# Row minimum of a graph attention stack: one fused operation against a scaling and a reduction over pairs, with new instruction orders

**Profile.** One profiled execution on the slowest core, in us unless ns is written; L12 is line 12 of the kernel. 1 busy time (PEld: TensorE's weight loads), 2 busy tenths in 40 slices (PEclk: granted clock), 3 DMA queues, 4 the chain that ended last, 5 costly groups with the idle time before them and its releaser, 6 DMA issues.

```text
span 243.0 us, 5530 instructions; the slowest of 8 cores (241.0 to 243.0 us)
## 1 busy us (share of the span) xinstructions
PE 227.3 (94%) x1585; PEld 150.4 (62%) x1585; DVE 208.0 (86%) x742; ACT 191.1 (79%) x533; POOL 152.2 (63%) x170
## 2 busy tenths in 40 slices
PE   7999889998999799999999998999998999999992
PEld 2695347686787577779788675475443544546571
DVE  1569999999999999999858878969986888999785
ACT  3459999999999889998995785979854755677660
POOL 3339788799889567894766658365353473424551
PEclk9999999999999999999999999999999999999999
DMA  5996200000000000000002002021134242200104
GB/s 146 238 253 188 80 0 3 3 0 4 1 3 0 0 5 0 0 3 1 4 0 43 4 0 46 0 43 26 22 64 70 43 86 43 46 0 3 43 16 119
DMA packets 23536, 10.03 MB, mean 41 GB/s; under 512 B 13393, under 2 KB 22865, under 8 KB 23506
## 3 DMA queue, kind: packets, MB, share of 16 engines
q1 hardware_dynamic: 21378, 8.62, 14.8%
q10 hardware_dynamic: 2128, 1.05, 1.4%
HBM read 5.47 MB, written 1.05 MB: 27 GB/s over the span
## 4 chain that ended last, share of the span: by engine, by line
PE 45%; POOL 19%; DVE 19%; issue 9%; DMA 3%; DVEq 1%; ACT 1%; SPq 1%; POOLq 0%; ACTq 0%
PE banks L522 9%; PE banks L524 9%; PE banks L523 9%; POOL prob L1155 5%; PE banks L658 5%; POOL ln_rstd_t L1103 3%; PE banks L772 3%; DVE logit L1350 2%; PE banks L647 2%; DMA first_sb<-in_first 2%; DMA nat<-hs_lo 2%; POOL l_mask_t L1128 2%; DVE ln_stats_t L1274 2%; POOL k_rows L1166 1%; PE banks L700 1%
## 5 line engine op out<-in xcount | busy, mean ns | idle before, releaser
L927 ACT ACTIVATE prob<-prob,negmax 128x128 f32<-128x128 f32 x128 | 49.4, 395 | 0.1
L1204 POOL TENSOR_TENSOR hs_lo<-hs,hs_hi 128x512 f16<-128x512 f32 x17 | 20.3, 1194 | 36.7 <-DVE hs_hi L1541 24.2
L1155 POOL TENSOR_TENSOR prob<-prob,rowinv 128x512 f32<-128x512 f32 x31 | 32.6, 1066 | 13.5 <-DVE rowinv L1374 13.4
L658 PE MATMUL banks<-u_t,probT 128*128 128x128 f32 x256 | 31.2, 276 | 0.0
L658 PEld LDWEIGHTS banks<-u_t,probT 128*128 128x128 f32 x256 | 30.3, 192 | 0.9
L1350 DVE CUSTOM_DVE_ANT_0 logit<-banks,l_mask_t 128x128 f32<-128x128 f32 x128 | 28.2, 286 | 1.0 <-PE banks L626 0.5
L927 ACT ACTIVATION_READ_ACCUMULATOR prob<-prob,negmax 128x1 f32 x128 | 24.9, 195 | 0.0
L522 PE MATMUL banks<-agg_hi_t,wih_hi 128*128 128x512 f16 (+1 forms) x63 | 23.2, 369 | 0.2 <-DVE agg_lo_t L1471 0.2
L523 PE MATMUL banks<-hs_lo,whh_hi 128*128 128x512 f16 (+1 forms) x63 | 23.2, 369 | 0.0
L524 PE MATMUL banks<-hs_hi,whh_lo 128*128 128x512 f16 (+1 forms) x63 | 23.2, 369 | 0.0
L522 PE MATMUL banks<-hs_hi,whh_hi 128*128 128x512 f16 (+1 forms) x63 | 23.2, 369 | 0.0
(11 more groups left out here) (211 smaller groups left out, 655.5 us busy)
## 6 DMA issues: line engine op xcount, KB each, us to landing
xw<-in_x SPq DMA_DIRECT2D x4, 256.0 KB, 7.5
adj_in<-in_adj SPq DMA_DIRECT2D x4, 256.0 KB, 7.5
out<-xw ACTq DMA_DIRECT2D x3, 256.0 KB, 2.5
weight_sb<-in_weight SPq DMA_DIRECT2D x1, 589.5 KB, 8.9
fc_sb<-in_fc SPq DMA_DIRECT2D x2, 256.0 KB, 4.2
fc_sb<-in_fc SPq DMA_DIRECT2D x1, 512.0 KB, 7.4
gru_sb<-in_gru SPq DMA_DIRECT2D x1, 512.0 KB, 9.9
out<-xw ACTq DMA_DIRECT2D x2, 128.0 KB, 2.5
```

Of the source, the lines that this page charges most:

```text
L658: last = mm(bank_of(st)[:, 0:D], probT[:, b % RPT, cols(h)], u_t[:, b % RU, cols(h)], start=(h == 0), stop=(h == HEADS - 1))
L927: a.activation(prob[:, b % RP, cols(h)], prob[:, b % RP, cols(h)], ACT.Exp, scale=sign, bias=negmax[:, b % RP, h:h + 1], accum_out=rowsum[ ...
L1155: p.tensor_tensor(four(prob[:, b % RP, c]), four(prob[:, b % RP, c]), rowinv[:, b % RP, 4 * half:4 * half + 4].unsqueeze(2) .broadcast_to( ...
L1204: p.tensor_tensor(hs_lo[:, g, :], hs[:, g, :], hs_hi[:, g, :], ALU.subtract)\
```

**Old kernel.**

- time, median of 3 runs: 244.41 us (244.33 to 244.98)
- the profiled execution's own time: 244.8 us
- its span on the slowest core: 243.0 us (cores 241.0 to 243.0)
- TensorE matmul busy: 227.3 us, 94%
- VectorE busy: 208.0 us, 86%
- ScalarE busy: 191.1 us, 79%
- GpSimd busy: 152.2 us, 63%
- granted TensorE clock, mean: 0.998

**Computes.**

```python
h = jnp.maximum(_layernorm(x, axis=-1), 0.0)
# layer 0: attention with 8 heads
feat_proj = (h @ fc_w + fc_b).reshape(bs, n, HEADS, dim).transpose(0, 2, 1, 3)
q = feat_proj @ q_w + q_b
k = feat_proj @ k_w + k_b
logits = q + jnp.swapaxes(k, -1, -2)
masked = logits + (1.0 - adj[:, None]) * -1e9
masked = jax.nn.leaky_relu(masked, negative_slope=0.01)
attn = jax.nn.softmax(masked, axis=-1)
out = (attn @ feat_proj).transpose(0, 2, 1, 3).reshape(bs, n, HEADS * dim)
x = x + sigmoid(out @ fp_w + fp_b + h)
# layer 1: attention with one head, layer 2: (1 + eps) * h + adj @ h through two dense layers,
# layer 3: five steps of a gated recurrent unit, m = h @ weight[l], agg = A.T @ m, h = gru(agg, h)
```

**Patch.** Before, SM is one operation in place on the 8 row minima m of a graph: min(0.01 m, m). After, the minima are written to every second element of a tile of pairs; one operation writes 0.01 m beside each, and a second, which waits for the first to complete, takes the minimum over each pair into the tile that the exponentials read. The exponentials wait for the second signal. The lists of TensorE, ScalarE, VectorE and GpSimd are made anew. No step of layer 0 to 3 is added to or taken from the lists as a whole; besides the order and the banks, the engine of some steps changes. VectorE's LK steps go from 1, 4, 7, 12, 15 to 1, 8, 15, the others being ScalarE's; NM:12,1 and ADJ:2 go from VectorE to GpSimd, AL:3 from GpSimd to VectorE; VectorE hands the copies U:0,1 1,0 4,1 6,0 6,1 8,0 11,1 13,1 to ScalarE and takes U:0,0 3,1 5,0 8,1 10,0 10,1 11,0 12,0 14,0 14,1; it hands over four PT halves and takes four. In the recurrent layer it hands DF of steps 2, 4, 9, 12, 14, 20 to GpSimd and takes 7 and 10, hands over HW of 14 and takes 7, 10, 13, 15, hands over LO of 15 and takes 2, 3, 4.

```diff
 ORDER = {
     "vector": """
-        PK:0 LN:0,0 PK:1 AE:0 AM:0 HT:0,0 PQ LN:0,1 PG:0 KQ:0 LN:0,2 PG:1 PE S:0 HT:0,1 PS SM:0 S:1 S:2 U:0,1 E:0 LK:1 U:1,0
-        U:2,1 PW:0 SM:1 S:3 PT:0,0 SM:2 KQ:1 PT:0,1 PW:1 HT:0,2 E:1 U:2,0 S:4 LN:0,3 PR E:2 PW:2 PT:1,0 SM:3 KQ:2 O:0 PW:3
-        PT:2,0 LK:4 SM:4 E:3 U:3,0 S:5 U:4,0 PT:3,0 SM:5 E:4 PT:3,1 U:4,1 S:6 O:1 SM:6 O:2 O:3 S:7 E:5 X1:0 PT:4,1 LN:1,0
...
+        LN:0,0 PK:0 PK:1 AE:0 HT:0,0 LN:0,1 PQ AE:1 AL:1 PG:0 PG:1 AM:0 KQ:0 U:0,0 LN:0,2 S:0 HT:0,1 SM:0 PS S:1 PW:0 U:2,0
+        SM:1 S:2 E:0 LK:1 U:2,1 KQ:1 S:3 SM:2 E:1 PT:0,0 PT:0,1 SM:3 HT:0,2 PW:1 U:3,1 O:0 PE PR U:3,0 PT:1,0 PT:1,1 KQ:2 E:2
+        S:4 U:4,0 SM:4 E:3 S:5 O:1 LN:0,3 PT:2,0 PT:2,1 SM:5 PT:3,0 E:4 PT:3,1 S:6 PW:2 O:2 O:3 SM:6 PT:4,1 X1:0 E:5 LN:1,0
...
         negmax = sb("negmax", [128, RP, HEADS])
+        negpair = sb("negpair", [128, RP, HEADS, 2])
...
                     elif kind == "E":
                         b = st[1]
-                        act.wait_ge(*s_negmax.at(b))
+                        act.wait_ge(*s_negmax.at(2 * b + 1))
...
                         for h in range(HEADS):
                             last = v.tensor_tensor_reduce(logit[:, b % RT, cols(h)], two_banks(st)[:, cols(h)],
                                                           l0_mask[:, g % 2, cols(j)], -1.0, 3e38, ALU.add, ALU.min,
-                                                          negmax[:, b % RP, h:h + 1])
+                                                          negpair[:, b % RP, h, 0:1])
                         last.then_inc(s_masked.sem, 1)
                     elif kind == "SM":
 
                         b = st[1]
-                        m = negmax[:, b % RP, :]
+                        pair = negpair[:, b % RP]
                         dve.wait_ge(*s_masked.at(b))
-                        v.scalar_tensor_tensor(m, m, 0.01, m, ALU.mult, ALU.min).then_inc(s_negmax.sem, 1)
+                        v.tensor_scalar(pair[:, :, 1], pair[:, :, 0], 0.01, None, ALU.mult).then_inc(s_negmax.sem, 1)
+                        dve.wait_ge(*s_negmax.at(2 * b))
+                        v.tensor_reduce(negmax[:, b % RP, :], pair, AX.X, ALU.min).then_inc(s_negmax.sem, 1)
```

More of the change, by code:

```diff
@@ L112 @@
     "tensor": """
[L113 to L125, removed]
@@ L126 @@
-        GI:14@1 GU:14@6 AG:15@7 GH:15@0 AG:16@3 GR:15@5 GI:15@6 GU:15@7 GH:16@5 GR:16@2 T:17@4 GI:16@6 GU:16@7 AG:17@4 XT:0@6
-        GH:17@2 T:18@0 GR:17@3 GI:17@1 GU:17@4 AG:18@0 GH:18@2 T:19@3 GR:18@1 GU:18@5 AG:19@1 GI:18@6 AG:20@2 XT:1@3 GR:19@0
-        GU:19@5 GH:19@4 GR:20@1 GI:19@0 GH:20@6 GI:20@4 GU:20@7 XT:2@4 XT:3@1 XT:4@0
+        PH:0@5 PH:1@5 PB@2 PH:2@5 HT:0,0@2 PQ:0@5 PQ:1 PG:0@1 PG:1@7 KQ:0@0 U:0@5,2 PO@3 S:0@0,1 HT:0,1@2 PS@5 U:1@7,6 S:1@0,1
+        PW:0@3 U:2@4,2 S:2@5,6 KQ:1@1 PH:3@4 PW:1@7 S:3@4,5 PH:4@0 PH:5@2 HT:0,2@6 PT:0@0,2 U:3@3,5 O:0@4 PT:1@2,1 KQ:2@6
@@ new lines @@
+        U:4@7,3 S:4@1,2 O:1@5 PW:2@4 S:5@0,1 PW:3@2 PT:2@7,3 S:6@0,1 PT:3@5,6 O:2@7 O:3@3 PT:4@5,1 U:5@7,4 S:7@5,6 O:4@3
+        PW:4@0 PT:5@1,3 U:6@4,7 S:8@5,6 HT:1,0@2 O:5@0 PT:6@3,4 D1:0@2 U:7@6,0 S:9@4,5 HT:0,3@1 V1:0@7 S:10@2,3 O:6@0 PT:7@4,7
+        S:11@2,3 KQ:3@1 U:8@6,0 PT1:0@5 U:9@2,6 PT:8@4,3 O:7@7 O1:0@6 U:10@0,5 S:12@1,2 PT:9@6,0 U:11@4,7 O:8@0 O:9@6
+        PT:10@5,2 S:13@6,7 Z:0@1 PT:11@4,5 O:10@2 S:14@4,5 O:11@0 U:12@1,3 U:13@4,7 U:14@1,0 H:0@3,2 PT:12@4,5 HT:1,1@0
+        S:15@1,2 Y:0@3 D1:1@4 PT:13@5,6 V1:1@0 O:12@7 HT:1,2@4 O:13@3 HT3:0@1 U:15@6,2 PT1:1@5 AG:0@0 D1:2@4 PT:14@6,1 O1:1@3
@@ new lines @@
+        GR:0@2 GH:0@1 GI:0@4 GU:0@3 O:14@1 PT1:2@7 V1:2@6 PT:15@4,5 Z:1@3 O1:2@6 O:15@0 H:1@7,2 GH:1@3 AG:1@5 Y:1@7 GR:1@6
+        Z:2@2 HT:1,3@7 GI:1@5 GU:1@0 H:2@1,4 D1:3@5 HT3:1@6 Y:2@4 V1:3@5 AG:2@1 PT1:3@3 O1:3@0 GI:2@5 GH:2@6 GR:2@7 GU:2@3
+        AG:3@4 GH:3@0 Z:3@6 GR:3@5 H:3@7,6 GI:3@0 HT3:2@2 Y:3@7 GU:3@6 GH:4@2 AG:4@0 AG:5@6 GH:5@1 GR:4@3 GI:4@5 HT3:3@0
+        GR:5@4 GU:4@1 GI:5@7 AG:6@3 GU:5@4 GR:6@5 AG:7@7 GH:6@0 GU:6@4 GI:6@3 GH:7@6 GH:8@0 GR:7@2 GI:7@1 AG:8@5 GU:7@3 GR:8@7
+        GU:8@2 GI:8@3 AG:9@1 GH:9@5 GR:9@4 AG:10@1 GU:9@7 GI:9@2 GH:10@0 GU:10@3 GR:10@7 AG:11@1 GH:11@5 GI:10@6 GR:11@3
@@ L129 @@
+        GU:11@1 GI:11@2 AG:12@6 GH:12@3 GH:13@4 GR:12@7 AG:13@0 GU:12@6 GI:12@5 GI:13@7 T:16@0 GR:13@1 GH:14@5 AG:14@6 GU:13@1
+        GR:14@0 GI:14@4 GU:14@3 AG:15@1 GH:15@0 AG:16@3 GR:15@4 GI:15@6 GU:15@7 GR:16@3 GI:16@0 T:17@1 GH:16@4 GU:16@6 AG:17@5
+        XT:0@2 T:18@7 GH:17@4 GR:17@6 AG:18@5 GI:17@1 GU:17@7 T:19@0 GH:18@2 GR:18@7 AG:19@6 GU:18@3 GI:18@4 AG:20@6 GI:19@1
+        GH:19@7 GR:19@2 XT:1@5 GR:20@6 GU:19@2 GH:20@3 GU:20@7 GI:20@0 XT:2@5 XT:3@1 XT:4@7
     """,
     "scalar": """
-        PX PF LA:0,0 PB HT:0,0 PQ PG:0 KQ:0 PG:1 LA:0,1 PO PL:0 PL:1 PL:2 HT:0,1 PS U:0,0 LK:0 E:0 PW:0 KQ:1 U:1,1 LA:0,2 PW:1
@@ L132 @@
[L132 to L139, removed]
@@ L140 @@
-        GR:14 GN:13 T:16 AG:15 GU:14 GN:14 GR:15 AG:16 HI:14 GN:15 GU:15 GR:16 T:17 AG:17 GU:16 GN:16 T:18 GR:17 GU:17 AG:18
-        XT:0 GN:17 T:19 GR:18 AG:19 GU:18 AG:20 GN:18 GR:19 GU:19 GR:20 GN:19 XT:1 GU:20 GN:20 XT:2 XT:3 XT:4
+        PF PX LA:0,0 PB HT:0,0 PQ PG:0 PG:1 KQ:0 LA:0,1 U:0,1 PL:0 PL:1 PO PL:2 HT:0,1 PS U:1,0 LK:0 U:1,1 PW:0 E:0 LA:0,2
+        KQ:1 E:1 PW:1 LK:2 HT:0,2 LK:3 E:2 KQ:2 E:3 LK:4 U:4,1 E:4 LK:5 PW:2 E:5 PT:4,0 X1:0 LK:6 PW:3 E:6 PW:4 LA:0,3 U:6,0
+        LK:7 U:6,1 HT:1,0 E:7 PT:6,0 E:8 HT:0,3 V1:0 L1:0 LK:9 LK:10 E1:0 U:8,0 KQ:3 PT1:0 E:9 LK:11 E:10 E:11 LA:2,0 U:11,1
@@ new lines @@
+        PT:10,0 PT:10,1 LK:12 X1:1 PT:11,0 PT:11,1 Z:0 E:12 LK:13 X1:2 E:13 H:0 PT:12,1 HT:1,1 PT:12,0 LK:14 U:13,1 E:14
+        PT:13,0 L1:1 PT:13,1 E1:1 HT:1,2 N:0 V1:1 HT3:0 U:15,0 I:0 PT1:1 AG:0 E:15 PT:14,0 L1:2 GR:0 GH:0 E1:2 GU:0 GN:0
+        LA:2,1 V1:2 PT1:2 PT:15,0 Z:1 PT:15,1 X1:3 H:1 AG:1 LA:2,2 GR:1 Z:2 GH:1 HT:1,3 GU:1 H:2 GN:1 N:1 HT3:1 L1:3 E1:3 V1:3
+        PT1:3 AG:2 HI:1 GR:2 GH:2 LA:2,3 AG:3 GN:2 Z:3 GU:2 GH:3 N:2 H:3 GR:3 HT3:2 I:2 GN:3 GU:3 GH:4 AG:4 GH:5 AG:5 GR:4
+        HI:3 HT3:3 N:3 I:3 GR:5 GN:4 AG:6 GU:4 GN:5 GU:5 GR:6 GU:6 AG:7 GN:6 GR:7 AG:8 GU:7 GN:7 GR:8 GU:8 AG:9 GN:8 GR:9 HI:8
@@ L142 @@
+        AG:10 GU:9 GN:9 HI:7 GU:10 GR:10 AG:11 GN:10 GR:11 GU:11 AG:12 GN:11 HI:10 GR:12 AG:13 GU:12 GN:12 T:16 GR:13 AG:14
+        GU:13 GR:14 GN:13 GU:14 AG:15 GN:14 AG:16 GR:15 HI:14 GU:15 GN:15 GR:16 T:17 GU:16 AG:17 GN:16 T:18 GR:17 AG:18 GU:17
+        T:19 GN:17 XT:0 AG:19 GR:18 GU:18 AG:20 GN:18 GR:19 GR:20 GU:19 GN:19 GU:20 XT:1 GN:20 XT:2 XT:3 XT:4
     """,
     "vector": """
-        PK:0 LN:0,0 PK:1 AE:0 AM:0 HT:0,0 PQ LN:0,1 PG:0 KQ:0 LN:0,2 PG:1 PE S:0 HT:0,1 PS SM:0 S:1 S:2 U:0,1 E:0 LK:1 U:1,0
@@ L145 @@
-        U:2,1 PW:0 SM:1 S:3 PT:0,0 SM:2 KQ:1 PT:0,1 PW:1 HT:0,2 E:1 U:2,0 S:4 LN:0,3 PR E:2 PW:2 PT:1,0 SM:3 KQ:2 O:0 PW:3
-        PT:2,0 LK:4 SM:4 E:3 U:3,0 S:5 U:4,0 PT:3,0 SM:5 E:4 PT:3,1 U:4,1 S:6 O:1 SM:6 O:2 O:3 S:7 E:5 X1:0 PT:4,1 LN:1,0
-        U:5,1 U:6,0 SM:7 S:8 U:6,1 LK:7 PT:5,1 HT:1,0 S:9 SM:8 E:6 U:7,0 U:7,1 D1:0 O:4 M1:0 E:7 HT:0,3 O:5 PT:6,0 E:8 PT:6,1
-        S:10 PW:4 SM:9 O:6 SM:10 KQ:3 E1:0 PT:7,0 S:11 PT:7,1 O1:0 AE:1 E:9 U:8,0 O:7 PT:8,0 PT:8,1 LN:2,0 U:9,0 U:9,1 E:10
-        SM:11 S:12 PT:9,0 O:8 PT:9,1 X1:1 U:11,1 SM:12 S:13 LK:12 E:11 SM:13 LN:1,1 U:12,1 S:14 PT:11,0 SM:14 E:12 PT:11,1 O:9
@@ L150 @@
[L150 to L157, removed]
@@ L158 @@
-        GM:18 AG:19 GI:18 XT:1 AG:20 ZD:18 GM:19 GI:19 GM:20 GI:20 ZD:19 HW:19 DF:20 ZD:20 XT:2 XT:3 XT:4
+        LN:0,0 PK:0 PK:1 AE:0 HT:0,0 LN:0,1 PQ AE:1 AL:1 PG:0 PG:1 AM:0 KQ:0 U:0,0 LN:0,2 S:0 HT:0,1 SM:0 PS S:1 PW:0 U:2,0
+        SM:1 S:2 E:0 LK:1 U:2,1 KQ:1 S:3 SM:2 E:1 PT:0,0 PT:0,1 SM:3 HT:0,2 PW:1 U:3,1 O:0 PE PR U:3,0 PT:1,0 PT:1,1 KQ:2 E:2
+        S:4 U:4,0 SM:4 E:3 S:5 O:1 LN:0,3 PT:2,0 PT:2,1 SM:5 PT:3,0 E:4 PT:3,1 S:6 PW:2 O:2 O:3 SM:6 PT:4,1 X1:0 E:5 LN:1,0
+        U:5,1 U:5,0 O:4 S:7 E:6 PW:3 PT:5,0 PW:4 SM:7 PT:5,1 S:8 HT:1,0 O:5 LK:8 SM:8 PT:6,1 D1:0 E:7 M1:0 U:7,1 S:9 S:10
@@ new lines @@
+        HT:0,3 E:8 U:7,0 O:6 S:11 PT:7,1 SM:9 E1:0 PT:7,0 SM:10 KQ:3 U:9,1 U:8,1 U:9,0 SM:11 E:9 O:7 PT:8,0 O1:0 U:10,0 LN:2,0
+        PT:9,1 E:10 PT:8,1 PT:9,0 S:12 U:10,1 O:8 E:11 O:9 SM:12 U:11,0 S:13 X1:1 LN:1,1 O:10 Z:0 S:14 O:11 SM:13 E:12 U:12,0
+        U:12,1 X1:2 U:13,0 U:14,0 U:14,1 E:13 LN:1,2 HT:1,1 SM:14 S:15 Y:0 D1:1 LN:3,0 AL:3 M1:1 LA:3,0 LK:15 E:14 N:0 HT:1,2
+        O:12 O:13 U:15,1 SM:15 AG:0 E1:1 D1:2 PT:14,1 M1:2 O1:1 E:15 LN:2,1 GM:0 GI:0 AE:2 O:14 ZD:0 HW:0 HI:0 Z:1 E1:2 O1:2
@@ new lines @@
+        O:15 LN:2,2 X1:3 LN:1,3 AG:1 Y:1 LA:1,3 LN:3,1 Z:2 GM:1 GI:1 HT:1,3 D1:3 M1:3 N:1 ZD:1 E1:3 HW:1 I:1 Y:2 AG:2 O1:3
+        LN:2,3 LN:3,2 GM:2 GI:2 AE:3 LA:3,2 AG:3 Z:3 ZD:2 HW:2 HI:2 LO:2 N:2 GM:3 GI:3 Y:3 LN:3,3 ZD:3 AG:4 LA:3,3 HW:3 AG:5
+        GM:4 LO:3 N:3 GI:4 GM:5 GI:5 AG:6 ZD:4 DF:5 ZD:5 HW:5 HI:5 GM:6 GI:6 AG:7 ZD:6 HW:4 HW:6 HI:6 GM:7 AG:8 GI:7 HI:4 LO:4
```

(14 more changed lines are left out.)

**Outcome.** The edit cost 2.2% of the run time.

The changed kernel takes 249.77 us (median of 4 runs, 249.13 to 250.35), against 244.37 us for the kernel before in the same comparison: a ratio of 1.0218, 95% interval 1.0185 to 1.0250. That is 5.4 us slower, where 0.8 us was forecast.

A forecast was written before the change was run, and what follows sets the result against it. VectorE and ScalarE were taken to pace the attention stage, with TensorE bounding what reaches the end. Half of 2 us added work, +1 us, and -0.2 us for gaps: 244.4 + 0.8 = 245.2 us, range 242.6 to 247.4 us.

The forecast's parts named there:

- Sizes of the two operations: On VectorE, row minima: two operations of 150 to 200 ns each replace one of 188 ns, 3.2 us more for 16 graphs.
- VectorE's net of +0.5 us: VectorE: 3.2 us, a u copy (0.67) and a mask (0.4) added; leaky operations (2.4) and a normalisation (1.56) removed.
- For ScalarE +1.5 us was forecast: ScalarE, attention stage: takes two leaky operations of about 1.05 us, loses one copy, net some +1.5 us, without slack.
- Half of it reaches the end: Attention stage: half of the 2 us added on VectorE and ScalarE reaches the end, +1 us, bounded by TensorE.
- 247.6 us if all 3.2 us arrive: The opposite extreme: all 3.2 us of added VectorE work on the row minima reaches the end, giving 247.6 us.
- Rearranged gaps, -0.2 us: The new lists' rearranged gaps were taken to give back 0.2 us of the kernel's time.
- The side that the prediction gave a chance of 0.34: Faster by over 0.3%, chance 0.34: new lists close TensorE's gaps, 3.35 us at 20-60 us and 2.35 us until 105 us.
- the 2 us named there: 2 us of TensorE's gaps between 20 and 105 us gained with nothing lost, said to give 242.6 us.

**Why the prediction was wrong.**

**The main cause.** The change cost 5.4 us (244.37 to 249.77 us), by two causes of like size that add. With the two operations alone, in the old orders, the kernel took 246.93 us against 244.45: the second instruction on VectorE, in a stage where that engine is busy for 97 to 98% of the time, costs 2.5 us. With the new orders alone it took 247.55 us: 3.1 us. With the new orders and five more matmuls of zeros (fillers that keep TensorE busy) ahead of the first transpose of the normalised input it took 245.46 us. So some 2 us of the orders' loss is TensorE at half its clock at some time between 11 and 19 us, mostly on cores where it had waited 0.5 to 1.3 us for the first transpose near 10 us. The time is that of the slowest of eight cores; in the profiled executions seven of eight were hit with the new orders alone and four with both changes. With both, the slowest core starts its first exponential 3.6 us later than the slowest core before (26.98 against 23.34 us), needs 1.4 us more from the first to the last (96.8 against 95.4 us), and 0.5 us more from there to the end.

**Sizes of the two operations.** The prediction took 150 to 200 ns for each small operation, 3.2 us more in all. In the old orders that held well: 205 and 170 ns on seven of eight cores, and VectorE's busy time rose from 208.05 to 211.13 us on the same core. In the new orders the first of them took 505 ns, as it was held until a GpSimd instruction ended; 8.1 us for 16, not 3. The old operation put into the new orders took 486 ns, so this is a matter of what GpSimd does at that moment, not of the operation.

**VectorE's net of +0.5 us.** The prediction set the leaky operations and the normalisation that leave VectorE against the added work. The page says +4.4 us (208.0 to 212.4). Two things were off. The pair added 7.8 us and not 3.2, as each of the scalings was counted free of GpSimd. And the moved steps were not all counted: VectorE takes over ten copies of u tiles and gives up eight, two more (1.6 us) and not one, and the steps of the recurrent layer that change engine were left out; all that is not the pair came to -3.4 us, where the prediction's terms give -2.9. These terms add up to a net of +0.3 us, not the +0.5 that was written. For ScalarE +1.5 us was forecast and +2.0 us came (191.1 to 193.1).

**Half of it reaches the end.** The prediction let half of the work added to the two full engines through. With the operations alone the stage passed on all of it: the stretch from the first to the last exponential grew from 95.42 to 98.76 us, 3.3 us, and 2.5 us arrived at the end. Half was too little. The prediction did name this, 247.6 us if all 3.2 us arrive, but as an extreme; for the operations alone (246.93 us) it was the nearer figure. The measured 249.77 us lies above even that, as it has the orders' loss on top.

**Rearranged gaps, -0.2 us.** This step failed outright: the new orders were put at -0.2 us and cost 3.1 us. They were taken as a small gain or nothing, from the stage between 20 and 105 us, and there they are a gain: the exponentials take 93.8 us with the new orders alone against 95.4 us, in spite of the hold. The side that the prediction gave a chance of 0.34, that the new lists close gaps of TensorE, is right for this stage and no more. (244.4 less the 2 us named there is 242.4 us, not 242.6.) The prediction looked at no row of the first 20 us, where TensorE's new list has eight matmuls of zeros (steps PH) no longer ahead of the first transpose but far behind it. That is where the orders lose most. The trace after shows it: TensorE waits 1.26 us for the transpose's input on the slowest core, is granted 0.50 of its clock from 12 to 18 us, and the first exponential starts at 27.0 us, while cores with no fall start it at 23.5 to 24.2 us. The matmuls of 512 columns follow each other by 0.43 us there, and by 0.22 us at full clock. The Trainium skill, TensorE: Matmul & The Clock Gate, section "Wait — 56ns, not 53.3ns?", has 426.7 and 215.7 ns for these. The trace agrees.

**What is left open.** The last 1.1 us of the orders at full clock. On the slowest core the first exponential starts 0.7 us later, the exponentials take 1.6 us less, and the part behind them takes 1.9 us more, as TensorE waits longer there for a transposing transfer and for VectorE. Which moved steps cause these waits was not tried. That with both changes together the added matmuls gave back 1.3 us (249.77 to 248.47), and not 2.1, has a partial answer: in the profiled execution of that kernel, the slowest of its five, the clock of four cores fell between 130 and 140 us, on each after TensorE had waited 2.0 to 2.1 us for a transfer. In the profiled execution of the changed kernel no core fell there, though TensorE waited for the same transfer for up to 2.0 us. How often such a fall happens wasn't tried.

**What to carry to other kernels.**

When a diff reorders an engine's list, read the first microseconds as closely as the busy stage: filler matmuls that look like dead work may be what keeps TensorE's clock; here five of them put back were worth 2.1 us with the new orders alone and 1.3 us with both changes. In a stage where VectorE is 97 to 98% busy, splitting one tiny operation into two dependent ones costs its full length and the wait, here 0.2 us for each of 16 graphs, of which 2.5 of 3.3 us arrived at the end. The length of a tiny operation between SBUF tiles is not a constant: it depends on what GpSimd has under way, so take its minimum and its maximum from the trace as well as its mean.

**What the runs showed of the hardware that was not expected.**

- A VectorE operation on 8 elements of each partition took 0.11 to 1.20 us. All that took over 0.26 us end within 0.05 us of a GpSimd instruction. It was 505 ns for a scaling with one input, 501 ns for a form with two inputs, 507 ns with dense rows, and 486 ns for the old in-place form, all in the same order; 205 and 186 ns in the other order. The reduction of the same tile was 169 to 173 ns throughout. Which GpSimd instruction is under way decides. Over the eight cores of all eight profiles there are 1,024 of these operations. Of those that began under a GpSimd operation with two inputs and 512 columns that had 0.15 us or more to run, all 521 ended with it. None of the 64 under a GpSimd operation with two inputs and 4 columns was held (0.15 to 0.16 us), and the 159 under a GpSimd scaling of a mask, with one input, took 0.15 to 0.26 us. The 280 with no such instruction under way took 0.11 to 0.17 us.
- Cores of one execution, with one program, differed in the clock they were granted: of the kernel after, 1.00 between 10 and 20 us on four cores, 0.83 on two and 0.66 on two; of the orders alone, 1.00 on one, 0.83 on four and 0.66 on three. The wait before the first transpose does not settle it core by core: two cores of the kernel after fell to 0.83 with a wait of 0.28 us or none shown, and one core with the added matmuls waited 0.80 us and did not fall. With five more matmuls of zeros, some 1.1 us of TensorE's time, it was 1.00 on all eight, in both kernels.
